# Four graph layers on eight cores: score and value groups of a pair placed together, probabilities shared by two engines, new orders on all engines

### Which function is being tuned?

```python
h = jnp.maximum(_layernorm(x), 0.0)
x = x + gnn0(h, adj)      # sum of 3 hops: h @ Wk[k], then transition @ ..., relu
h = jnp.maximum(_layernorm(x), 0.0)
x = x + gnn1(h, adj)      # graph attention, softmax over nodes, elu
h = jnp.maximum(_layernorm(x), 0.0)
x = x + gnn2(h, adj)      # three graph convolutions
h = jnp.maximum(_layernorm(x), 0.0)
# gnn3: 8 heads of 64
q, k, v = split(h @ W_qkv)
dots = einsum('bhid,bhjd->bhij', q, k) * scale          # masked
attn = softmax(dots) * 0.33 + 0.33 * adj + 0.33 * exp(-adj)
out = einsum('bhij,bhjd->bhid', attn, v)
x = x + out @ W_out + b_out
```

### What was edited?

1. TensorE's list has s_dots(0, n) and s_dots(1, n) next to each other in every pair n, and likewise s_attend(0, n) and s_attend(1, n). Before, other steps stood between them nearly everywhere.
2. Quarters 0 and 2 of the probabilities are multiplied on GpSimd, quarters 1 and 3 on VectorE, each in one 128x512 operation in place of four of 128x128.
3. The order of the steps on every engine, of the loads and stores, and the table of banks are new. At the start, 12 warming matmuls become 4, with 8 and 4 more at later places (before: 2 more), and the loads start with the biases.

```diff
-    WARM_UP = 12
+    WARM_UP = 4
...
+            load_bias_rows()
+            load_columns()
+            load_weight("k1")
             load_x(1)
-            load_columns()
             load_wv_t()
             load_weight("k2")
...
@@ GpSimd's list
+            probs(2, 1)
...
+            probs(0, 1)
...
+            probs(0, 8)
+            probs(2, 8)
             x3_bias(8)
...
             def s_probs(q, n):
                 dve.wait_ge(*upto(f"inv_exps{q}", n))
-                for i in range(HALF):
-                    last = dve.tensor_scalar(half(exps, q)[:, i, :], half(exps, q)[:, i, :], half(inv_exps, q)[:, i:i + 1], None, ALU.mult)
-                last.then_inc(sem[f"attn{q}"], 1)
+                dve.tensor_tensor(half(exps, q), half(exps, q), half(inv_exps, q).unsqueeze(2).broadcast_to([P, HALF, N]), ALU.mult)\
+                    .then_inc(sem[f"attn{q}"], 1)
...
@@ TensorE's list
             keep_clock(WARM_UP)
             pe.wait_ge(sem["const_set"], 3)
-            attention_constant()
+            biases()
+            keep_clock(8)
             attention0()
             f_transpose0(1)
-            keep_clock(2)
-            f_hop2_hi(1)
+            attention_constant(bias_rows=1)
+            attention1()
+            f_hop2_hi(1, att0=1)
             f_hop2_lo(1)
             f_hop1(1)
...
-            s_dots(0, 4, q=4, attn_T1=3)
-            s_attend(1, 3, attn_T3=3)
-            s_project_hi(0, 3, attn_T2=3)
-            s_project_hi(1, 3, sup_a=6)
-            s_dots(1, 4, ot0_lo=3, y1=7)
...
+            s_dots(0, 4, trans=8, sup_b=5, ot0_lo=3, q=4)
+            s_dots(1, 4)
...
+            s_attend(0, 4, attn_T0=4, attn_T2=4)
+            s_attend(1, 4)
+            s_dots(0, 5, k_01=5, k_23=5, q=5, v=4)
+            s_dots(1, 5)
```

More of the change, by code:

```diff
@@ L419, in _ @@
             power(0, 3)
+            power(1, 1)
+            power(0, 4)
+            power(1, 2)
             distance(1)
[L421 to L429, removed]
+            power(2, 1)
+            x2_bias(1)
+            power(1, 3)
             power(0, 5)
-            x2_bias(1)
-            power(2, 1)
-            power(1, 3)
@@ L434, in _ @@
             power(0, 6)
+            power(1, 4)
             x2_bias(2)
             power(2, 2)
-            power(1, 4)
-            power(0, 7)
+            masks(1)
+            bias(1)
+            power(3, 1)
+            distance(2)
+            power(2, 3)
+            power(0, 7)
+            x2_bias(3)
+            x3_bias(1)
+            masks(2)
+            power(2, 4)
+            bias(2)
             power(1, 5)
-            x3_bias(1)
             power(0, 8)
-            power(3, 1)
@@ L443, in _ @@
-            x2_bias(3)
-            power(2, 3)
+            probs(2, 1)
+            masks(3)
+            distance(3)
+            probs(0, 1)
+            x2_bias(4)
             power(1, 6)
             power(3, 2)
-            masks(3)
-            x2_bias(4)
-            power(2, 4)
+            x3_bias(2)
+            bias(3)
+            power(3, 3)
+            probs(0, 2)
+            probs(2, 2)
             power(2, 5)
-            bias(3)
+            x2_bias(5)
+            masks(4)
@@ L452, in _ @@
             distance(4)
[L453 to L458, removed]
             power(1, 7)
             power(2, 6)
-            power(1, 8)
[L462 to L467, removed]
+            probs(2, 3)
+            x3_bias(3)
+            bias(4)
+            probs(0, 3)
+            masks(5)
+            power(3, 4)
@@ L468, in _ @@
+            distance(5)
+            bias(5)
+            x3_bias(4)
+            x2_bias(6)
+            power(3, 5)
+            probs(0, 4)
+            probs(2, 4)
+            power(1, 8)
             distance(6)
             masks(6)
+            power(2, 7)
+            x2_bias(7)
             bias(6)
-            distance(7)
[L472 to L478, removed]
@@ L479, in _ @@
-            masks(7)
+            x3_bias(5)
+            probs(2, 5)
+            probs(0, 5)
+            power(3, 6)
+            x2_bias(8)
+            power(2, 8)
+            masks(7)
+            distance(7)
             bias(7)
+            probs(0, 6)
+            probs(2, 6)
+            x3_bias(6)
             masks(8)
             distance(8)
-            x3_bias(6)
-            bias(8)
             power(3, 7)
@@ L487, in _ @@
             power(3, 8)
+            bias(8)
+            probs(0, 7)
+            probs(2, 7)
+            probs(0, 8)
+            probs(2, 8)
             x3_bias(8)
@@ L734, in _ @@
[L734 to L737, removed]
+            f_exp1(2)
+            f_h1(4)
+            relu_hi(2, 1)
+            relu(2, 1)
+            f_neg(2)
+            f_elu(2)
             f_wh(3)
             f_logits1(3)
-            relu_hi(2, 1)
-            f_h1(4)
+            s_sup_b(1)
+            f_exp1(3)
+            f_trans_T(5)
+            f_h0(6)
+            f_agg1(5)
+            f_neg(3)
+            f_apply2(2)
+            f_wh(4)
@@ L742, in _ @@
+            f_sup2(6)
+            f_elu(3)
+            f_logits1(4)
+            s_h3(1)
+            f_exp_adj(2)
+            f_row_logit(6)
+            f_zt(2)
+            f_exp0(6)
+            f_exp1(4)
+            s_q(1)
             relu_hi(1, 2)
-            relu(2, 1)
             relu(1, 2)
[L745 to L748, removed]
+            f_neg(4)
+            f_apply2(3)
+            f_elu(4)
+            s_v(1)
+            f_zt(3)
@@ L801, in _ @@
-            s_q(2)
+            relu_hi(2, 3)
             relu_hi(1, 4)
             relu(1, 4)
-            f_exp_adj(4)
+            s_exps(3, 1)
+            f_wh(5)
+            relu(2, 3)
+            s_exps(1, 1)
+            s_sup_a(4)
+            f_sup2(7)
+            s_h3(2)
+            f_row_logit(7)
+            f_h1(6)
+            f_exp0(7)
+            s_sup_b(3)
             s_k_01(2)
+            f_trans_T(7)
+            f_logits1(5)
+            s_q(2)
+            f_exp1(5)
@@ L821, in _ @@
+            f_exp1(6)
+            f_apply2(5)
+            f_h1(7)
+            s_k_01(3)
+            f_neg(6)
+            f_elu(6)
+            s_q(3)
+            s_ot(0, 2)
+            s_ot(1, 2)
+            s_exps(2, 3)
+            s_exps(1, 3)
+            s_exps(3, 3)
+            f_zt(5)
+            s_exps(0, 3)
+            f_apply2(6)
+            s_v(3)
+            f_wh(7)
+            f_zt(6)
             relu_hi(1, 5)
             relu(1, 5)
-            f_wh(6)
+            s_h3(4)
@@ L840, in _ @@
+            s_ot(1, 3)
+            f_exp0(8)
+            s_sup_a(6)
+            s_ot(0, 3)
+            s_sup_b(5)
+            s_k_01(4)
+            f_trans_T(8)
+            s_exps(3, 4)
+            f_logits1(7)
+            s_exps(0, 4)
+            relu_hi(2, 6)
+            s_exps(1, 4)
+            relu(2, 6)
+            f_agg1(8)
+            s_exps(2, 4)
+            s_v(4)
+            s_h3(5)
             f_exp1(7)
+            s_sup_b(6)
+            s_q(5)
             f_neg(7)
+            f_exp_adj(6)
@@ L1213, in _ @@
+            f_att1(1)
             f_apply1(2)
[L1214 to L1232 removed]
@@ L1249, in _ @@
+            f_stats2(1)
+            f_x1(3)
+            f_h1_lo(2)
+            norm_shift(2, 1)
+            f_stats1(3)
+            f_wh_logits(2)
+            f_transition(4)
+            f_apply1(3)
+            f_stats0(5)
+            low_part("wout", D)
+            f_zt_lo(1)
+            f_apply0(5)
+            f_h1_lo(3)
+            f_stats0(6)
+            f_hops(4)
+            f_h0_lo(5)
+            f_x1(4)
+            f_cap(2)
+            y_lo(1, 1)
             f_stats1(4)
@@ L1250, in _ @@
             f_wh_logits(3)
-            low_part("wout", D)
+            f_maxima1(2)
+            f_apply1(4)
+            f_apply0(6)
+            f_att1(2)
+            f_transition(5)
+            f_h1_lo(4)
+            y_lo(2, 1)
+            f_pos(2)
+            f_cap(3)
+            f_x2(2)
+            f_maxima1(3)
+            f_stats2(2)
+            f_att1(3)
+            f_wh_logits(4)
+            f_h0_lo(6)
+            s_x3(1)
+            norm_shift(2, 2)
+            s_stats3(1)
@@ L1265, in _ @@
-            f_transition(6)
-            f_pos(3)
+            f_att1(4)
+            f_stats2(3)
+            f_transition(6)
+            norm_shift(2, 3)
+            y_lo(1, 2)
+            f_stats1(5)
+            f_pos(4)
+            f_x2(4)
+            f_zt_lo(3)
+            f_stats2(4)
+            norm_shift(2, 4)
+            f_apply0(7)
             f_apply1(5)
-            s_x3(1)
             f_stats0(8)
-            s_stats3(1)
+            y_lo(1, 3)
+            f_zt_lo(4)
+            s_k_23(1)
@@ L1312, in _ @@
[L1312 to L1317 removed]
+            s_max(2, 1)
+            s_max(3, 1)
+            s_max(0, 1)
+            s_rsum(2, 1)
+            s_max(1, 1)
+            f_hops(6)
+            f_x1(6)
```

(289 more changed lines are left out.)

1098 lines of the change are left out of this document (355 added, 743 removed), and 50 rows, old and new, of the table BANK.

### What does the profiler show before the change?

How to read it: one execution, slowest core, us unless ns; L and a number is a source line. 1 busy time by engine, 2 the same in 40 slices (tenths; PEclk the granted TensorE clock), 3 DMA queues, 4 the chain that set the end, 5 groups by cost and what they waited for, 6 DMA issues and landing times.

```text
span 314.3 us, 7379 instructions; the slowest of 8 cores (312.5 to 314.3 us)
## 1 busy us (share of the span) xinstructions
PE 300.1 (95%) x2424; PEld 271.1 (86%) x2424; DVE 251.3 (80%) x1001; ACT 194.4 (62%) x630; POOL 71.9 (23%) x98
## 2 busy tenths in 40 slices
PE   7998899999999999999999999999999999999986
PEld 2888799899989879888999799988998979989875
DVE  2698899999998996698288869896857898549893
ACT  1556775679556996566365468786446684238561
POOL 2017430321510131134013202122440222120001
PEclk9799999999999999999999999999999999999999
DMA  5957501011100000010000000000100000000002
GB/s 142 307 67 174 200 19 50 3 50 35 34 3 17 2 2 3 2 50 2 18 2 24 27 2 3 0 2 1 36 33 2 0 4 33 2 35 1 2 0 70
DMA packets 14895, 11.49 MB, mean 37 GB/s; under 512 B 2949, under 2 KB 13962, under 8 KB 14858
## 3 DMA queue, kind: packets, MB, share of 16 engines
q1 hardware_dynamic: 14858, 11.03, 12.6%
HBM read 8.93 MB, written 2.10 MB: 35 GB/s over the span
## 4 chain that ended last, share of the span: by engine, by line
PE 53%; DVE 33%; issue 5%; DMA 4%; ACT 4%; SPq 0%; DVEq 0%; ACTq 0%
PE ps L1561 48%; DVE area_a L1153 5%; DVE ps L1142 4%; PE ps L1864 3%; DVE stats L942 3%; DVE hn L955 3%; DVE row_max L1142 2%; DMA area_a<-l_wqkv 2%; DVE h_lo L966 2%; DMA x<-l_wv_t 2%; PE ps L1575 1%; ACT area_a L663 1%; DVE y_lo L1106 1%; DVE area_b L1160 1%; DVE mv L947 1%
## 5 line engine op out<-in xcount | busy, mean ns | idle before, releaser
L663 ACT ACTIVATE area_a<-ps,row_max 128x128 f32<-128x128 f32 x128 | 45.7, 396 | 13.5 <-DVE row_max L1142 13.2
L365 POOL TENSOR_TENSOR rstd<-veps,expo 128x2 f32<-128x2 f32 x32 | 24.0, 751 | 87.9 <-DVE veps L950 87.4
L1142 DVE CUSTOM_DVE_ANT_0 ps<-penalty,ps 128x128 f32<-128x128 f32 x128 | 32.8, 324 | 4.2 <-PE ps L1561 4.1
L663 ACT ACTIVATION_READ_ACCUMULATOR area_a<-ps,row_max 128x1 f32 x128 | 30.1, 235 | 0.0
L1153 DVE TENSOR_SCALAR area_a<-area_a,inv_exps 128x128 f32<-128x128 f32 x128 | 28.7, 290 | 0.5
L1561 PE MATMUL ps<-k_lo,h_hi 128*128 128x256 f32 (+1 forms) x96 | 27.4, 295 | 1.7 <-ACT h_hi L512 1.7
L942 DVE BATCH_NORM_STATS2 stats<-x 128x6 f32<-128x256 f32 x64 | 23.9, 415 | 5.6 <-DMA x<-x 5.4
L1561 PE MATMUL ps<-k_hi,h_hi 128*128 128x256 f32 (+1 forms) x96 | 26.7, 288 | 0.0
L1160 DVE TENSOR_TENSOR area_b<-ps,bias_T 128x512 f32<-128x512 f32 x32 | 21.4, 685 | 4.4 <-PE ps L1864 4.3
L1561 PE MATMUL ps<-k_hi,h_lo 128*128 128x256 f32 (+1 forms) x96 | 24.3, 302 | 0.3 <-DVE h_lo L966 0.3
L955 DVE TENSOR_SCALAR hn<-x,mv,rstd 128x256 f32<-128x256 f32 x48 | 19.4, 448 | 3.9 <-POOL rstd L365 3.8
(11 more groups left out here) (167 smaller groups left out, 943.0 us busy)
## 6 DMA issues: line engine op xcount, KB each, us to landing
x<-x SPq DMA_DIRECT2D x8, 256.0 KB, 3.5
out_x<-x SPq DMA_DIRECT2D x8, 256.0 KB, 2.2
area_a<-l_wqkv SPq DMA_DIRECT2D x3, 512.0 KB, 6.5
adj_ij<-adj SPq DMA_DIRECT2D x8, 128.0 KB, 3.5
adj_ji<-adj_t SPq DMA_DIRECT2D x8, 128.0 KB, 2.2
area_b<-l_wk SPq DMA_DIRECT2D x3, 256.0 KB, 7.3
area_c<-l_w SPq DMA_DIRECT2D x2, 256.0 KB, 6.2
area_c<-l_wout SPq DMA_DIRECT2D x1, 512.0 KB, 7.3
```

The source lines that it names most:

```text
L365: gp.tensor_tensor(rstd[k][n % 2][:, :], veps[k][n % 2][:, :], expo[:, :], ALU.pow).then_inc(sem[f"rstd{k}"], 1)
L663: e = act.activation(half(exps, q)[:, i, :], bank(f"dots{q}", n)[:, i * N:(i + 1) * N], ACT.Exp, bias=half(row_max, q)[:, i:i + 1], scale= ...
L1142: last = dve.tensor_tensor_reduce(out=scores, in0=penalty[n % 2][:, q // 2, :], in1=scores, scale=1.0, scalar=CAP, op0=ALU.add, op1=ALU.mi ...
```

### What were the times without the change?

| what | value |
|---|---|
| time, median of 3 runs | 318.16 us (317.79 to 318.27) |
| the profiled execution's own time | 316.12 us |
| its span (slowest core; others from 312.5) | 314.3 us |
| TensorE busy | 300.1 us (95%) |
| VectorE busy | 251.3 us (80%) |
| ScalarE busy | 194.4 us (62%) |
| GpSimd busy | 71.9 us (23%) |
| TensorE busy in 0 to 10, 10 to 20, 20 to 40 us | 7.60, 9.88, 17.53 us |
| TensorE busy in 40 to 280 us | 39.0, 38.9, 39.2, 39.2, 39.5, 39.6 us of each 40 |
| TensorE busy in 280 to 295, 295 to 314.3 us | 14.55, 15.19 us |

### What was predicted before the run?

The prediction took TensorE to bound the kernel: 318.16 us - 2.6 (groups together) - 0.3 (VectorE relieved, tail) + 1.0 (later start) = 316.3 us, with a range of 313.0 to 319.6 us.

### What happened to the run time?

The edit saved 3.7% of the run time.

The kernel takes 306.34 us (305.7 to 306.96, 4 runs) where the kernel before takes 317.98 us in the same comparison: 11.6 us less, ratio 0.9633, 95% interval 0.9607 to 0.9659. Some executions of the kernel before ran slower, with cores of one die at a lower clock (up to 345.7 us), and the medians and ratios leave them out.

A forecast was written before the change was run, and what follows sets the result against it.

The forecast's parts named there:

- TensorE bounds the kernel: Whole kernel: TensorE busy 300.1 us of a 314.3 us span, so only its work, gaps, start or tail move the end.
- a pair of half-array groups costs an extra exit and entry: On TensorE: putting together 8 score and 7 value group pairs saves 15 x about 0.17 = 2.6 us.
- TensorE's idle time in the middle is small already: Middle of the kernel: moving multiplies off VectorE gains little there, so only 0.3 us is counted, in the tail.
- The relief of VectorE: Half of 128 probability multiplies (28.7 us busy) leave VectorE for GpSimd; 0.3 us gained in the tail.
- The start: Before the first hop: loads issued ahead of x delay it about 2.5 us, partly hidden; 1.0 us lost.
- The way to the slower side: Tied groups lose filler work, GpSimd slows VectorE or transposes: 0.3 us idle per pair, start 2 us later, 320.3 us; slower 0.24.

### Why was the prediction wrong: it had no term for the orders?

The main cause of the 11.6 us is that TensorE, which sets the end, hardly waits any more once the pipeline is full. From 40 us to its last matmul it lost 9.4 us to stalls of over 0.2 us before and 1.5 us after, worked out from the starts of the matmuls; its visible idle time between 40 and 280 us went from 4.6 to 1.1 us. The new orders do this together with the two other parts, and runs show that neither of these two does it alone: with twelve pairs of half-array groups (16 matmuls of 64 rows or 64 columns for each graph of a pair) put together in the old orders the kernel got 1.1% slower, with the probabilities shared between VectorE and GpSimd in the old orders 0.5% faster. In the new orders, parting eleven pairs by moving a neighbouring step between them cost the whole gain (317.5 us), mostly through the moved steps. No run has the new orders alone, so their share is what the others leave. Point by point:

- That TensorE bounds the kernel, so that only its work, its gaps and the two ends count, was right. It is why every term is read on that engine.
- That a pair of half-array groups costs an extra exit and entry, 2.6 us in all for 15 pairs at 0.17 us (its own rows gave 0.19 us), was right in mechanism and a little small: with a small matmul between the groups of 16 pairs the kernel took 310.49 us, with the same matmul ahead of them 307.26 us, so 3.2 us, at least 0.20 us for each. In the traces the time lost on the ways in and out fell by 3.6 us, from 4.5 to 0.9 us. The page "TensorEngine Tiling (Array Packing)" of the Trainium skill, section Key Properties, says that changing the tiling mode drains TensorE; these two runs agree, with at least 0.20 us for one exit and entry.
- The step that failed: "TensorE's idle time in the middle is small already", hence no term for the new orders. 4.6 us of visible idle time was small against 240 us but 1.5% of the kernel, more than any term of the sum. After the change 1.1 us of it was left. And it was only the visible part: the time lost after 40 us was 15.9 us. A profile page that says 95% busy doesn't say that 5% is all there is to win, since a stall shorter than the overlap of two matmuls counts as busy.
- The relief of VectorE was put at 0.3 us, in the tail. It was mis-sized: with all probabilities back on VectorE and everything else as changed the kernel took 309.6 us, which is 1.6% more by the ratios to the kernel before, or 5 us (3.3 us by the medians of two sets of runs), and with eleven pairs of groups parted as well the same step cost 5.7 us. The prediction looked for the relief in the tail, and 1.0 us of waiting for probabilities did lie there, at 304.5 us; but TensorE's idle time between 40 and 280 us also went back from 1.1 to 3.9 us when VectorE had all of them again. The transposes' own waits are not what the relief removed: they were 2.8 us in seven waits before and none after, came back as only 0.4 us with all probabilities on VectorE in the new orders, and kept 2.3 us with the probabilities shared in the old ones. So the new orders, with the groups together, removed most of these, and the relief shows in other waits, 0.8 us for VectorE's low part of h and 1.3 us at 230.3 us whose cause stays open.
- The start was put at 1.0 us lost. On the cores shown, work on x began 5.3 us later and not 2.5, the first hop (the first layer's product) began 5.8 us later, and 3.2 us of that was still missing at 40 us. One reason is the loads put ahead of x. The other is the clock. From 15.91 to 20.6 us the matmuls of 258 columns start 0.215 us apart, and from 20.7 us those of 256 columns 0.12 us apart: 1.2 and then 2.4 GHz by their pace (the granted clock reads 1.00 throughout on this core, but 0.50 on another core at the same slow pace). Before the change the slow stretch after the first hop's start ended at 13.1 us. After it all eight cores began the first hop at the slow pace, before it three of the eight. How much of the 3.2 us is loads and how much is clock was not separated.
- The way to the slower side, tied groups that leave nothing to cover the waits, is real: it is what happened with the groups put together in the old orders, 1.1% slower and 5.6 us of waits for VectorE's probabilities. The new lists avoid it. The number given for it, 320.3 us, is not the sum of its terms: 0.3 us for each of 8 pairs and a start 2 us later give 319.7 us, or 320.7 us if the 2 us come on top of the 1.0 us.

The parts add up only roughly, because they depend on each other: 3.2 us for the extra ways in and out, 3 to 5 us for VectorE's relief in the new orders (1.5 us in the old ones), and some 3 to 5 us for the orders, which is what remains of 11.6 us and already has the worse start taken off. That remainder was not isolated by a run. With the groups parted and the probabilities back on VectorE, the new orders took 323.3 us, 2.1% more than the kernel before; but that kernel also has the moved steps, which cost some 9 us where only the groups were parted, so it doesn't price the orders.

### What carries over to other kernels?

When one engine is 95% busy and in-order, read its losses from the starts of its instructions against their own pace, not from its idle time; here 15.9 us were lost after 40 us, where 4.6 us showed as idle up to 280 us and 1.5 us from there to the last matmul. Keep half-array matmuls together, at 0.20 us or somewhat more for each extra exit and entry, but only with lists of the other engines that deliver the softmax in time: the same merging in lists made for parted groups cost more than it brought (321.8 us against 318.5 us). An undo that moves steps also moves deadlines; to price an adjacency, put a small neutral instruction in two places instead, and check in the trace that it changes nothing else in either place. A wait that goes away when several parts change together belongs to none of them until each is undone: here the waits for the probabilities seemed VectorE's, and mostly went with the new orders.

### What did the runs show of the hardware that was not expected?

- GpSimd holds VectorE up. Timelines of VectorE and GpSimd in the kernel after:

```profile
87.87 2.84 DVE L1122 TENSOR_TENSOR y_lo<-y,y_hi 128x256 fp32r<-128x256 f32 x2
```

```profile
87.70 1.31 POOL L397 TENSOR_TENSOR x_biased<-x,bias_rows 128x512 f32<-128x512 f32 x1
88.95 1.48 POOL L403 TENSOR_TENSOR x_biased<-x,bias_rows 128x512 f32<-128x512 f32 x1
```

Two operations that take 0.42 us each elsewhere took 2.84 us, each as if it had to outwait one GpSimd operation. Their mean rose from 422 to 534 ns with the change, through four of 32 that took 0.95 to 1.51 us; each of the four began while GpSimd was at an operation on two tiles (x_biased or bias_T), and none while it multiplied probabilities. With all probabilities on VectorE in the new orders the mean stays at 535 ns, so it is the orders that made these meet. "SBUF — State Buffer" of the Trainium skill, section SBUF: two separate sides, says that between a VectorE operation with two SBUF inputs and a GpSimd operation that reads SBUF, the one that starts first holds a shared port pair for its whole instruction and the other waits; this trace agrees, with 1.4 and 1.5 us for operations of 0.42 us. TensorE had no wait at that place, so it cost nothing here.

- GpSimd multiplied a 128x512 tile by a broadcast column in 1.09 us, less than the 1.28 us of its 128x512 additions, from which the prediction took its price.
- Going from matmuls of 64 rows straight to matmuls of 64 columns costs as much as going to full-array ones. In the changed kernel 32 matmuls of 64 rows take 1.98 us from their start to that of the 64-column ones; with a full-array filler behind them they take 1.99 us to the start of the filler.
- After its warming matmuls the changed kernel ran its first real matmuls at half pace for 10 us: on the core shown, the eight with two columns from 10.38 us took 1.87 us, against 1.03 us for the same eight before. Ahead of them the engine had done 4 warming matmuls, the biases and 8 warming matmuls, and had idled 0.8 us.
